# Cross-attention and expert-FFN block on one core: 16-bit score products, second-norm rows turned by DMA, and a reordered attention loop

**Profiler page.** The page is one execution under the profiler, slowest core; times in us unless marked ns, Lnnn a source line. Parts: engine busy times, 40 slices in busy tenths (PEclk is TensorE's granted clock), DMA queues, the critical chain, the costliest instruction groups (busy, mean ns, idle before and its releaser), DMA issues.

```text
span 1063.9 us, 22992 instructions
## 1 busy us (share of the span) xinstructions
PE 982.2 (92%) x8378; PEld 649.1 (61%) x8378; DVE 584.7 (55%) x1089; ACT 516.8 (49%) x894; POOL 462.3 (43%) x382
## 2 busy tenths in 40 slices
PE   2989999999999997789998999999999999999994
PEld 2445555655555554666776776666666667676662
DVE  6928888888887777485443443333333333333331
ACT  2446787787777666573543542232222322232321
POOL 3235666665665555327864601223232323223232
PEclk9989999999999999899999999999999999999998
DMA  9706677677774223458999857666776666666654
GB/s 325 290 11 163 207 238 238 225 220 247 238 205 140 100 80 120 138 162 306 384 360 327 292 174 123 104 101 106 106 105 111 95 111 99 106 102 106 103 87 50
DMA packets 188655, 180.93 MB, mean 170 GB/s; under 512 B 125443, under 2 KB 125958, under 8 KB 188422
## 3 DMA queue, kind: packets, MB, share of 16 engines
q1 hardware_dynamic: 168928, 135.38, 43.6%
q0 software_dynamic: 17792, 42.74, 21.1%
q10 hardware_dynamic: 1830, 1.36, 0.4%
HBM read 61.30 MB, written 91.40 MB: 144 GB/s over the span
## 4 chain that ended last, share of the span: by engine, by line
PE 76%; DVE 13%; DMA 4%; ACT 3%; issue 2%; POOL 1%; SPq 0%; DVEq 0%; ACTq 0%
PE psum L446 61%; PE psum L438 6%; PE psum L1320 5%; DMA arena<-in_ffn_w 2%; PE psum L1322 2%; DVE small L1060 2%; DVE arena L1057 2%; DVE psum L1070 2%; DVE arena L1075 2%; DVE arena L1077 2%; PE psum L1356 1%; DMA arena<-in_x 1%; ACT arena L722 1%; DVE arena L972 1%; PE psum L1455 1%
## 5 line engine op out<-in xcount | busy, mean ns | idle before, releaser
L446 PE MATMUL psum<-arena 128*128 128x256 f16 (+3 forms) x5496 | 761.4, 299 | 10.8 <-ACT arena L681 5.2
L446 PEld LDWEIGHTS psum<-arena 128*128 128x128 f16 (+1 forms) x5496 | 472.8, 98 | 271.3 <-issue 8.5
L910 POOL DMA_INDIRECT out<-arena x78 | 121.0, 1551 | 322.9 <-DVE arena L1307 322.6
L438 PE MATMUL psum<-small,arena 128*128 128x128 f16 x1344 | 97.9, 224 | 47.8 <-POOL arena L809 19.4
L789 ACT ACTIVATE arena<-arena 128x512 f32 x78 | 56.2, 722 | 171.7 <-DVE arena L1307 171.7
L438 PEld LDWEIGHTS psum<-small,arena 128*128 128x128 f16 x1344 | 81.1, 100 | 69.5 <-issue 29.5
L1289 DVE CAST arena<-arena 128x512 f16<-128x512 f32 x78 | 33.3, 427 | 163.4 <-ACT arena L774 163.4
L774 ACT ACTIVATE arena<-psum,small 128x256 f32<-128x256 f32 x156 | 65.4, 470 | 114.6 <-PE psum L446 114.6
L1307 DVE SCALAR_TENSOR_TENSOR arena<-psum,arena 128x512 f32<-128x512 f32 x78 | 58.6, 751 | 95.3 <-PE psum L446 93.5
L814 POOL TENSOR_TENSOR arena<-arena 128x1024 f16<-128x1024 f32 x32 | 68.0, 2125 | 90.8 <-ACT arena L629 90.8
L839 POOL TENSOR_TENSOR arena<-arena 128x512 f16<-128x512 f32 x32 | 47.7, 1492 | 72.4 <-ACT arena L667 72.4
(11 more groups left out here) (152 smaller groups left out, 951.9 us busy)
## 6 DMA issues: line engine op xcount, KB each, us to landing
sorted_rows<-arena SPq DMA_DIRECT2D x26, 804.0 KB, 5.2
arena<-in_ffn_w SPq DMA_DIRECT2D x72, 256.0 KB, 4.1
xrows<-arena SPq DMA_DIRECT2D x32, 512.0 KB, 2.7
arena<-in_x SPq DMA_DIRECT2D x56, 256.0 KB, 4.0
arena<-xrows SPq DMA_DIRECT2D x32, 256.0 KB, 5.6
out<-arena SPq DMA_DIRECT2D x32, 256.0 KB, 4.3
x_parts<-arena SPq DMA_DIRECT2D x24, 256.0 KB, 4.4
arena<-xrows POOLq DMA_DIRECT2D x18, 256.0 KB, 6.3
```

The source lines that it names most:

```text
L438: last = eng.transpose(dst[:, h, k, :], src_hi_lo[:, h, k * P:(k + 1) * P], ident)
L446: last = eng.matmul(dst, lhs(a, k), rhs(c, k), start=(n == 0), stop=(n == 3 * KB - 1))
L910: pool.indirect_dma_start(out=out[:, :], out_offset=bass.IndirectOffsetOnAxis(ap=slot_meta[:, n % NMETA, u, 0:1].bitcast(U32), axis=0), in ...
```

**Starting point.**

| | us |
|---|---|
| median of three runs | 1067.81 (1067.41 to 1067.93) |
| the profiled execution, its own time | 1065.62 |
| its span | 1063.9 |
| PE busy in the span | 982.2 (92%) |
| VectorE / ScalarE / GpSimd busy | 584.7 / 516.8 / 462.3 |
| mean granted TensorE clock | 0.983 of full speed |

**Reference program.**

```python
# x (4,1024,512); ctx (4,64,512); H=16 heads of 32; 8 experts, top 2, hidden 512
def cross(xq, c, tau, delta):
    q = heads(xq @ Wq.T + bq); k = heads(c @ Wk.T + bk); v = heads(c @ Wv.T + bv)
    s = (einsum('bhqd,bhkd->bhqk', q, k) * tau + delta) / sqrt(32)
    return merge(softmax(s) @ v) @ Wo.T + bo
def ffn(x):
    shared = silu(x @ sh_up + sh_up_b) @ sh_down + sh_down_b
    comb = top2_renormalised(softmax(x @ gate_w.T))
    h = silu(einsum('nd,edh->neh', x, up_w) + up_b)
    return einsum('ned,ne->nd', einsum('neh,ehd->ned', h, down_w) + down_b, comb) + shared
x = x + cross(layernorm(x), ctx, tau, delta)
x = x + ffn(layernorm(x))
```

**Patch.** Scores: keys and q are kept as high and low 16-bit parts (q is scaled by tau and by 16, keys no longer by tau, the exponential divides by 16), and each score block is three 16-bit products in the place of one float32 product. q is projected one tile further ahead. One bank of the next scores goes in front of the output transposes, the other behind them. The second-norm rows of all but the last two tiles are no longer transposed by TensorE and copied by ScalarE but read back from DRAM by a transposing DMA; their gate product comes two rounds later. ScalarE scales the staged weights in place and GpSimd, no longer VectorE, subtracts for their low parts. The shared bias is added by VectorE in the shared-FFN loop instead of by GpSimd in the attention loop. The zero fills of the sorted rows come in a different order and later. The prologue loads context and key weights first, makes all keys and values ahead of the q projections, and does the first norm in two groups.

```diff
 def scores(m, banks=(0, 1)):
-  for a in range(2):
+  for a in banks:
     for j in range(2):
-      pe.matmul(bank[...], qT[:, qi, g, col:col + P], kblk[:, b, g, :], ...)      # float32
+      for k, (h, i) in enumerate(PRODUCTS):
+        pe.matmul(bank[...], qT[:, h, qi, g, col:col + P], kblk[:, i, b, g, :], ...)  # float16
 # TensorE, round n
     transposes(pe, probT_ps, phl[:, n % 2], PAIRS)
-    if n >= 2: n_turn(n - 2)
+    if n >= 4:
+        pe.wait_ge(olo_done, n)
+        gate_product(n - 4)
     if n >= 1: project_o(n - 1)
...
-    if scores_early: next_scores(n + 2)
-    q = n + KB + 1
+    q, c = n + KB + 2, n + 2
     if q < TILES: ... project_q(q)
+    if c < TILES: scores(c, (0,))
     transposes(pe, turn16_ps, ohl, KB).then_inc(oturn_done, 1)
-    if n >= 2: gate_product(n - 2)
-    if not scores_early: next_scores(n + 2)
+    if c < TILES: scores(c, (1,))
 # ScalarE
 def q_out(q, ...):
-    act.activation(qT[...], src, ACT.Identity, bias=bq_c, scale=1.0 / WSCALE).then_inc(q_ready, 1)
+    act.activation(qT[:, HI, ...], src, ACT.Identity, bias=bq_t, scale=tau_k[:, b:b + 1])
+    act.wait_ge(q_ready, q)
+    act.activation(q_f, src, ACT.Identity, bias=bq_t, scale=tau_k[:, b:b + 1]).then_inc(q_hi, 1)
 # ScalarE, round n
     act.activation(pT, probT_ps, ACT.Copy).then_inc(pT_ready, 1)
-    if n >= 2: n_turned(n - 2)
+    if n >= 4: gate_out(n - 4)
     exps(n + 1); guess_2(n)
-    act.activation(early_weights(n, HI), wstage[...], ACT.Copy, scale=WSCALE).then_inc(wst_hi, 1)
     q_out(q, ...); n_hi(n - 1); guess_1(...)
     act.activation(oT, turn16_ps, ACT.Copy).then_inc(oT_ready, 1)
-    if n >= 2: gate_out(n - 2)
+    act.activation(early_weights(n, HI), wstage[...], ACT.Copy, scale=WSCALE)
+    act.activation(wstage[...], wstage[...], ACT.Copy, scale=WSCALE).then_inc(wst_hi, 1)
     x_hi(m)
 # GpSimd, round n
     p_lo(n + 1)
+    q_lo(n + KB + 2)
     pool.tensor_tensor(hl[:, D:], xn2, hl[:, 0:D], ALU.subtract).then_inc(nlo_done, 1)
-    pool.tensor_tensor(x1, x1, shb_b, ALU.add).then_inc(xrow_ready, 1)
+    pool.tensor_tensor(early_weights(n, LO), wstage[...], early_weights(n, HI), ALU.subtract)
     x_lo(m)
 # VectorE, round n
-    dve.scalar_tensor_tensor(out=early_weights(n, LO), in0=wstage[...], scalar=WSCALE, ...)
 # SyncE, round n
+    sp.wait_ge(xrow_stored[k % 2], 16 * (k // 2 + 1))          # k = n - 2
+    sp.dma_start_transpose(nT[:, k % 2]..., xrows_16[k, :, 2 * D:]).then_inc(nT_landed[k % 2], 16)
-    if 2 <= n < 2 + 2 * FILLS - FIRST_FILLS: fill(FIRST_FILLS + n - 2)     # n = 2 to 19
+    if 2 <= n < 2 + FILLS - FIRST_FILLS: fill(FIRST_FILLS + n - 2)         # n = 2 to 6
+    elif SECOND_FILLS <= n < SECOND_FILLS + FILLS: fill(FILLS + n - SECOND_FILLS)   # n = 11 to 23
 # VectorE, shared FFN, tile n
+    dve.tensor_tensor(x1_rows[...], x1_rows[...], shared_bias, ALU.add).then_inc(x1_biased, 1)
 # prologue, TensorE
-    for m in range(TB): x_turn(m); keys(m) if m < KB else values(m - KB)
-    for q in range(KB + 1): ... scores(0) ahead of the last ...; project_q(q)
+    for g in range(QUADS): keys(g)
+    for b in range(B): values(b); x_turn(b - 1) behind it
+    for q in range(KB): project_q(q); x_turn(KB + q)
+    scores(0); project_q(KB); project_q(KB + 1)
```

More of the change, by code:

```diff
@@ L273, in build_program @@
         first_q_ps = (proj_ps, psum[:, 5, :])
+        value_ps = [psum[:, i, :] for i in (2, 3, 4, 1)]
         eturn16_ps = [psum[:, 0 + i, :].bitcast(F16).rearrange("p (h k t) -> p h k t", h=2, k=KB) for i in range(2)]
@@ L631, in k_out @@
+                    act.activation(prob[:, m % 2, :], prob[:, m % 2, :], ACT.Exp, scale=1.0 / WSCALE).then_inc(exp_done, 1)
                 def k_out(g):
-                    act.wait_ge(tau_loaded, 64)
                     act.wait_ge(k_mm, g + 1)
-                    act.activation(k_f[:, g], psum[:, g % 2, 0:B * SK].rearrange("p (b n) -> p b n", b=B),
-                                   ACT.Identity, bias=bk_c[:, g:g + 1]).then_inc(k_read, 1)
+                    for j in range(4):
+                        r = slice(j * DK, (j + 1) * DK)
+                        act.activation(kblk[r, HI, :, g, j * SK:(j + 1) * SK],
+                                       psum[r, g % 2, 0:B * SK].rearrange("p (b n) -> p b n", b=B),
+                                       ACT.Identity, bias=bk_c[r, g:g + 1])
@@ L638, in _ @@
+                    act.activation(k_f[:, g], psum[:, g % 2, 0:B * SK].rearrange("p (b n) -> p b n", b=B),
+                                   ACT.Identity, bias=bk_c[:, g:g + 1]).then_inc(k_hi, 1)
+                act.wait_ge(tau_loaded, 64)
+                act.wait_ge(cleared, 2)
+                k_out(0)
+                k_out(1)
+                first_guess_of(0, 0, HALF)
+                k_out(2)
+                k_out(3)
                 x_hi(0)
                 x_hi(1)
[L640 to L651, removed]
@@ L652, in _ @@
-                for q in range(KB + 1):
-                    q_out(q, src=first_q_ps[q % 2])
+                act.wait_ge(small_loaded, 64)
+                act.activation(gate[:, HI], gate_f, ACT.Copy, scale=WSCALE).then_inc(w_hi_ready, 1)
+                x_turned(0)
+                x_hi(2)
+                act.wait_ge(q_loaded, 16)
+                act.activation(wq[:, HI], wq_f, ACT.Copy, scale=WSCALE).then_inc(w_hi_ready, 1)
+                x_turned(1)
+                x_hi(3)
+                x_turned(2)
@@ new lines, in _ @@
+                first_guess_of(1, HALF, FIRST)
+                x_turned(3)
+                x_hi(4)
+                x_hi(5)
+                act.wait_ge(tau_ready, 1)
+                for q in range(KB):
+                    q_out(q, src=first_q_ps[q % 2])
+                    x_turned(KB + q)
+                    if q < 3:
+                        x_hi(q + 6)
+                for q in range(KB, KB + 2):
+                    q_out(q, src=first_q_ps[q % 2])
+                    guess_1((TB + q - 3) % 2, q - 3)
+                    x_hi(TB + q - 3)
@@ L797, in _ @@
             def _(pool):
-                pool.memset(ident, 0.0).then_inc(ident_cleared, 1)
-                pool.wait_ge(ident_cleared, 1)
+                pool.memset(ident, 0.0).then_inc(id_ready, 1)
+                pool.wait_ge(id_ready, 1)
                 pool.affine_select(out=ident, in_=ident, compare_op=ALU.not_equal, fill=1.0, base=0,
                                    pattern=[[-1, P]], channel_multiplier=1).then_inc(id_ready, 1)
-                for u in range(2):
-                    pool.iota(zero_rows[u][:, D:D + 1].bitcast(I32), pattern=[[0, 1]], base=TOKENS + u * P,
-                              channel_multiplier=1).then_inc(consts_ready, 1)
+                pool.iota(zero_row[:, D:D + 1].bitcast(I32), pattern=[[0, 1]], base=TOKENS,
+                          channel_multiplier=1).then_inc(consts_ready, 1)
                 def x_lo(m):
@@ L820, in _, with q_lo @@
                 pool.wait_ge(cleared, 2)
-                for m in range(FIRST):
-                    x_lo(m)
+                def q_lo(q):
+                    pool.wait_ge(q_hi, q + 1)
+                    half, k = (q // KB) % 2, q % KB
+                    pool.tensor_tensor(qT[:, LO, half, k, :], q_f, qT[:, HI, half, k, :], ALU.subtract
+                                       ).then_inc(q_ready, 1)
+                for m in range(6):
+                    x_lo(m)
+                for q in range(KB):
+                    q_lo(q)
+                    if q < 3:
+                        x_lo(q + 6)
+                for q in range(KB, KB + 2):
+                    q_lo(q)
+                    x_lo(TB + q - 3)
                 p_lo(0)
@@ L918, in _, with newton @@
             def _(dve):
-                for u in range(2):
-                    dve.memset(zero_rows[u][:, 0:D], 0.0).then_inc(consts_ready, 1)
-                    dve.memset(zero_rows[u][:, D + 1:], 0.0).then_inc(consts_ready, 1)
+                dve.memset(zero_row[:, 0:D], 0.0).then_inc(consts_ready, 1)
+                dve.memset(zero_row[:, D + 1:], 0.0).then_inc(consts_ready, 1)
                 dve.memset(ones3, 1.0).then_inc(consts_ready, 1)
                 dve.memset(eps_c, EPS).then_inc(consts_ready, 1)
-                def newton(dst, count, var, root, i, guess_done, steps_done, done):
+                def newton(dst, count, var, root, i, guess_done, steps_done):
                     y, u = root[:, i, 0:1], root[:, i, 1:2]
@@ L944, in max_sub, with moments, norm @@
                                       ALU.subtract).then_inc(sub_done, 1)
+                def moments(m):
+                    i, count = m % 2, m - TB
+                    dve.wait_ge(xin_loaded[i], 16 * ((m - TB) // 2 + 1))
+                    dve.bn_stats(stat1[:, i, :], xin[:, i, :]).then_inc(ln1_stats, 1)
+                    dve.wait_ge(ln1_stats, count)
+                    dve.bn_aggr(mv1[:, i, :], stat1[:, i, :]).then_inc(ln1_mv, 1)
+                def norm(m):
+                    i, count = m % 2, m - TB
```

(136 more changed lines are left out.)

351 lines of the change are left out of this document (161 added, 190 removed).

**After the run.** Faster: a run takes 1.5% less time than it did.

The changed kernel takes 1051.70 us (median of four runs, 1045.62 to 1054.70) against 1067.61 us (four runs) of the kernel before: a ratio of 0.985, 95% interval 0.9823 to 0.9876. The profiled execution took 1054.11 us, with a span of 1052.4 us and a mean granted clock of 0.962 (before: 0.983).

What follows compares the result with a forecast made beforehand. The prediction took TensorE to bound the attention loop, with ScalarE's cycle limiting the gain. It summed 1067.8 - 29 (loop) + 7 (DMA) - 2 (prologue) = 1044 us, range 1026 to 1060.

Steps and rivals of the forecast that it cites:

- The chain of a round: Attention loop: of a round's 11.66 us, nearly all on the chain of waits was said to be TensorE's.
- The loop's limit: Attention loop: TensorE alone would give 1.1 us a round, but ScalarE's own cycle was put near 10.8 us.
- The 18 us forecast for the first 21 rounds: Attention loop, rounds with first-norm rows: a gain of 0.85 us in each of 21 rounds, 18 us.
- The last rounds: End of the attention loop: a gain of about 1 us in each of the last eleven rounds, 11 us.
- DMA: Late attention rounds: a second transposing read beside fills brings the queue close to full, 7 us taken off the gain.
- The forecast's danger: Some 20 rounds: full DMA queue and GpSimd's longer list cost 1.2 us each, near 1080 us; slower by over 0.2%: 0.09.
- The prologue: Before the loop: TensorE starts earlier on keys, two first-norm tiles precede the first maxima on VectorE; 2 us gain.
- The shared FFN: Shared FFN: adding the shared bias on VectorE costs nothing, as TensorE bounds that stage.

**Why the prediction was right in direction and high in gain.**

The prediction gave 1044 us; 1051.7 us was measured, inside its range of 1026 to 1060. It added 29 us of gain in the attention loop and 2 us in the prologue, and took 7 us off for DMA: 24 us, where the medians differ by 15.9 us.

**Main cause.** The kernel is faster because a steady round of the attention loop (one tile) fell from 11.61 to 10.45 us, with 28.4 us gained between the first and the last tile, and the stages around the loop gave 16.9 us of it back in the trace. Three parts of the change make the round shorter. Transposing the second-norm rows by DMA is the largest by the round: with them on TensorE and ScalarE again the round took 10.98 us, the loop 13.6 us more, and the kernel 1063.0 us (ratio 0.9977 to the kernel before). The other two, 16-bit scores and a bank of scores ahead of the output transposes are substitutes in the steady loop: undone alone they cost 0.24 and 0.17 us a round, undone together 0.74 us (11.19 us), and the loop then took 26.0 us more; with its prologue 10 us shorter and the shared bias left out, that kernel still had no gain left (ratio 1.0003).

Over the whole loop the bank ahead of the transposes is worth as much as the rows (11.1 us, and a kernel of 1064.8 us without it), as it counts most in the last rounds, and the 16-bit scores alone are worth 0.7 us: with float32 scores the kernel took 1047.8 us, not to be told from 1051.7. The work moved between VectorE, GpSimd and ScalarE and the q projection one tile further ahead were not undone, so their share is not known.

**The chain of a round: misread.** The prediction took nearly all of a round of the kernel before for TensorE's work. Its chain of waits runs for 4.05 us of the 11.66 over VectorE (228.46 to 232.51 us), between the output projection and the output transposes:

```profile
228.49 0.70 DVE arena L1057
...
231.76 0.70 DVE arena L1077
```

So the round was a serial stretch over two engines, and the sum had no term for what shortens it by order alone, the bank of scores that now runs in those 4 us.

**The loop's limit: right in kind, its cost too high.** It was said that TensorE's savings alone would give 1.1 us a round, but that ScalarE's fuller list, about 9.5 us of work, would hold rounds near 10.8 us. Measured were 10.45 us, 1.16 us less than before, with the chain alternating between TensorE's list and one over VectorE and ScalarE. ScalarE was busy for 188.29 of 220 us, about 8.9 us a round. The 18 us forecast for the first 21 rounds were 23.0 us. That the loop's 28.4 us came so near to the 29 us forecast is luck: this miss and the next one cancel.

**The last rounds: wrong.** "About 1 us in each of the last eleven" was 5.4 us for all ten from round 21 on, and rounds 26 to 31 got slower by 2.8 us. They have no q projection. TensorE waits there for VectorE for 2.0 to 2.35 us at a time (3.32 us in the last), and its clock falls to 1.2 GHz: an output projection took 4.59 us in the place of 2.76. With eight unused products in each of these rounds they took 48.3 us in the place of 55.7, and with float32 scores, which leave waits of 1.91 us, 51.1 us. The granted clock between 380 and 400 us was 0.70, and 1.00 with the filling products. The Trainium skill (TensorE: Matmul & The Clock Gate, section on HAM oscillation) tells of a loop whose short bursts of matmuls are each followed by a longer wait for DMA and start at the lower clock. The trace agrees in kind: here the waits are for VectorE and shorter than the work between them.

**DMA: wrong.** The 7 us taken off for a full DMA queue did not come: its share in the loop rose from 0.73 to 0.92, and no round was longer for it. In the late rounds, for which they were taken off, the share was 0.40 (380 to 400 us). The forecast's danger, rounds held back by 1.2 us, did not show either.

**The prologue: the step that failed by most.** It was to gain 2 us, because TensorE starts earlier on the keys, less two first norms in front of the first maxima. It lost 9.6 us up to the first copy of turned probabilities, which ends it. TensorE did start on keys at 10.46 us, but with float32 scores that copy came at 72.64 us and not at 83.36 (before: 73.74): the low parts of keys and q cost the prologue 10.7 us, and without them it would have gained 1.1 us, near the 2 us forecast. VectorE subtracts for 9.72 us for the keys ahead of the q projections, and TensorE idles and then runs at the lower clock (a projection of 4.60 us for 2.75). The two first norms, which the prediction named, held only the first of two waits: with the maxima put ahead of them the copy came 2 us earlier, as ScalarE then waited for the store of tile 8. That the 16-bit scores have a price in the prologue was left out of the sum.

**The shared FFN: wrong.** "The shared bias costs nothing, as TensorE bounds that stage" does not hold for its first tiles, where VectorE has the routing to do: tiles 0 to 8 took 57.1 us, and 53.1 us in a kernel that left the bias out (52.8 before). From tile 8 to the end the changed kernel lost nothing (553.7 us, before 555.2). The stretch ahead of them grew from 26.9 to 31.4 us; leaving out the bias brought 29.5 us, turning the rows on TensorE again 30.5 us. The rest of it is not settled.

**What to carry to other kernels.**

Write down for each stage every engine's own cycle and the serial stretch that joins them: two edits that shorten the same stretch are not worth their sum, and each looks worth little when only it is undone. When work is taken from the engine that bounds a loop, look at the rounds where the loop is already lighter, at its ends, since there the same cut makes waits and can cost the clock. Price the one-time preparation that a cheaper inner form needs: here 0.24 us a steady round, and 0.7 us over the whole loop, was bought with 10.7 us ahead of the loop. And read a chain of waits with none of its pieces left out: a stretch on a second engine changes what a saving is worth.

**What the runs showed of the hardware.**

- In rounds of 10.4 to 11.7 us with one wait of 2.0 to 2.35 us each, TensorE's clock fell from 2.4 to 1.2 GHz behind three of the first four such waits (mean granted clock 0.70 between 380 and 400 us), while in the kernel before rounds with waits of 1.28 and 0.68 us kept 2.4 GHz (1.00). A lost clock shows in the duration of equal groups: the same 12 products took 2.75 and 4.6 us.
- Three 16-bit products of 256 columns for each of two blocks took 0.65 us, one float32 product each took 0.92 to 1.06 us. On TensorE the split form was the faster one.
- The bias addition on VectorE took 0.68 us in the median and up to 1.66 us:

```profile
L1312 DVE TENSOR_TENSOR arena<-arena x32: 681/684/1659, 439.9 to 630.2; 128x512 f32<-128x512 f32 x32
```

The longest lay beside GpSimd's subtractions between 439.6 and 442.5 us. The Trainium skill (SBUF — State Buffer, section Who interferes with whom) says that such an addition of two SBUF operands contends with GpSimd's reads; the trace agrees for this one addition, with these numbers.
